# A fill ahead of each scatter in the second scan, and the scatters two step numbers later

### Which function is being tuned?

```
xp = einsum('ntd,dh->nth', x, Wx) + b
def step(prev_h, xp_t):
    next_h = tanh(xp_t + prev_h @ Wh)
    return next_h, next_h
_, h = scan(step, h0, swapaxes(xp, 0, 1))
...
router_probs = softmax(einsum('bnc,ec->bne', h, router_w))
expert_weights, expert_idx = top_k(router_probs, 2)
out_all = gelu(h @ w1[e] + b1[e]) @ w2[e] + b2[e]      # for every expert e
out = sum over the two chosen experts of expert_weights * out_all
```

### What was edited?

GpSimd, once the step that a scatter waits for has come, first fills a scratch tile of 520 numbers a partition and waits for that fill, and then issues the scatter. Each scatter's step number is two higher (13 in place of 11), with the last one, that would be past the end, put at the end of the scan (128). The same 51 scatters stay in the scan and the same 13 behind it, where the fills keep their 128 numbers.

```diff
-        pause = sb("pause", [P, P])
+        LONG = 520
+        pause = sb("pause", [P, LONG])
...
         def scatter_step(c, k):
-            return (c + 1) * TC + 11 + 2 * k
+            return min((c + 1) * TC + 13 + 2 * k, T)
-        behind_scan = [(NCH - 2, k) for k in range(2 * JT) if scatter_step(NCH - 2, k) >= T]
+        behind_scan = [(NCH - 2, k) for k in range(3, 2 * JT)]
...
+                def rest(width=P):
+                    rests[0] += 1
+                    pool.memset(pause[:, 0:width], 0.0).then_inc(s_pause, 1)
+                    pool.wait_ge(s_pause, rests[0])
...
                     for k in range(2 * JT):
-                        if scatter_step(c, k) < T:
+                        if (c, k) not in behind_scan:
                             pool.wait_ge(s_h2, scatter_step(c, k) + 1)
+                            rest(LONG)
                             scatter(c, k)
```

More of the change, by code:

```diff
@@ L914, in fill @@
             eng.dma_start(xg_dram[bass.ds(end, P), :], pad[:, e, :]).then_inc(s_fill, 16)
-        pause = sb("pause", [P, P])
+        LONG = 520
+        pause = sb("pause", [P, LONG])
         s_pause = sem("gpsimd_paused")
         def scatter_step(c, k):
-            return (c + 1) * TC + 11 + 2 * k
-        behind_scan = [(NCH - 2, k) for k in range(2 * JT) if scatter_step(NCH - 2, k) >= T]
+            return min((c + 1) * TC + 13 + 2 * k, T)
+        behind_scan = [(NCH - 2, k) for k in range(3, 2 * JT)]
         left_over = behind_scan + [(NCH - 1, k) for k in range(2 * JT)]
         scatter_tiles = dict(zip((1, 2, 4, 5, 7, 9, 11, 13, 15, 17, 19, 21, 23), left_over, strict=True))
-        assert scatter_tiles[9] == (NCH - 1, 0) and scatter_step(NCH - 3, 2 * JT - 1) < T
+        assert scatter_tiles[9] == (NCH - 1, 0) and scatter_step(NCH - 2, 1) < T
         with nc.Block() as block:
@@ L1182, in _ @@
                 pool.tensor_copy(pad[:, :, D].bitcast(U32), padid[:]).then_inc(s_pad, 1)
+                rests = [0]
+                def rest(width=P):
+                    rests[0] += 1
+                    pool.memset(pause[:, 0:width], 0.0).then_inc(s_pause, 1)
+                    pool.wait_ge(s_pause, rests[0])
                 def step(m, scan_on, route_on):
@@ L1201, in _ @@
                 chunks(step)
[L1203 to L1208, removed]
                 def step(i, k, s, has_next, has_second):
```

### What does the profiler show before the change?

How to read it: one execution, slowest core, us unless ns; L and a number is a source line. 1 busy time by engine, 2 the same in 40 slices (tenths; PEclk the granted TensorE clock), 3 DMA queues, 4 the chain that set the end, 5 groups by cost and what they waited for, 6 DMA issues and landing times. The chain is left out here.

```text
span 714.4 us, 27247 instructions
## 1 busy us (share of the span) xinstructions
PE 592.5 (83%) x10479; PEld 449.8 (63%) x10479; DVE 435.9 (61%) x2041; ACT 392.0 (55%) x1112; POOL 404.6 (57%) x459
## 2 busy tenths in 40 slices
PE   2888888888779999999998767777767987799993
PEld 1556555555567776776766643433335977799992
DVE  1666666666557777777866325455565744355777
ACT  4666666666414555555554423222325866689883
POOL 4444555544428888898877421444443677656552
PEclk9999999999989999999999978555556999999997
DMA  7355656554596776667666033332111223222653
GB/s 256 120 208 210 225 194 224 214 207 180 222 275 181 215 205 182 192 199 197 190 174 210 4 137 106 112 122 68 36 52 38 58 81 85 71 63 73 217 176 111
DMA packets 111946, 108.73 MB, mean 152 GB/s; under 512 B 7136, under 2 KB 85472, under 8 KB 111440
## 3 DMA queue, kind: packets, MB, share of 16 engines
q1 hardware_dynamic: 107120, 97.66, 42.9%
q0 software_dynamic: 4320, 8.89, 3.7%
q10 hardware_dynamic: 384, 0.52, 0.2%
HBM read 59.43 MB, written 45.52 MB: 147 GB/s over the span
## 5 line engine op out<-in xcount | busy, mean ns | idle before, releaser
L515 POOL TENSOR_TENSOR sc<-sc,mx 128x1024 f32<-128x1024 f32 x64 | 121.0, 1897 | 46.8 <-DVE mx L673 46.8
L406 POOL TENSOR_SCALAR QD<-q_all,mask 128x128 f32<-128x128 f32 x126 | 88.5, 714 | 98.5 <-DVE pre L361 95.2
L673 DVE CUSTOM_DVE_ANT_0 sc<-banks,s2t 128x128 f32<-128x128 f32 x512 | 112.0, 286 | 43.5 <-PE banks L566 42.1
L1213 POOL DMA_INDIRECT expert_outputs<-yr,xr x71 | 75.5, 1063 | 60.6 <-issue 33.3
L1198 POOL DMA_INDIRECT expert_inputs<-rows,slotu x64 | 64.0, 1000 | 70.1 <-ACT h L1128 64.7
L731 ACT ACTIVATE PT<-banks 128x512 f32<-128x512 f32 x128 | 69.6, 596 | 60.5 <-PE banks L579 60.5
L1146 ACT ACTIVATE hid<-banks,w1b 128x128 f32<-128x128 f32 x284 | 80.7, 367 | 23.3 <-PE banks L1089 18.0
L352 DVE COPY s2stage<-banks 128x512 f32<-128x512 f32 (+1 forms) x90 | 76.6, 852 | 16.6 <-PE banks L253 16.6
L1128 ACT ACTIVATE h<-banks,bias 128x32 f32<-128x32 f32 x128 | 36.8, 287 | 87.3 <-PE banks L420 78.8
L253 PE MATMUL banks<-RK,QD 32*128 32x128 f32 x1024 | 78.5, 454 | 3.9 <-DVE s2stage L352 0.9
L1110 PE MATMUL banks<-w2b,hid 128*128 128x128 f32 x568 | 76.9, 279 | 5.7 <-ACT hid L1146 5.4
(11 more groups left out here) (145 smaller groups left out, 1065.5 us busy)
## 6 DMA issues: line engine op xcount, KB each, us to landing
s_scratch<-s2stage SPq DMA_DIRECT2D x32, 1024.0 KB, 4.8
s2t<-s_scratch SPq DMA_DIRECT2D x64, 512.0 KB, 4.8
xr<-expert_inputs SPq DMA_DIRECT2D x71, 64.5 KB
xz<-in_xz SPq DMA_DIRECT2D x8, 512.0 KB, 5.8
yb<-expert_outputs SPq DMA_DIRECT2D x16, 256.0 KB
w2all<-in_w2b SPq DMA_DIRECT2D x8, 320.0 KB
w1a<-in_w1b SPq DMA_DIRECT2D x8, 258.0 KB
k_all<-in_xT SPq DMA_DIRECT2D x1, 2048.0 KB, 10.4
```

Source lines behind the costliest of these rows:

```text
L406: op = pool.tensor_scalar(QD[G % 3][:, :, h, :], q_all[:, :, quad(G)].rearrange("p b t -> p t b"), mask[:, h:h + 1], None, ALU.mult)
L515: pool.tensor_tensor(sc[U % RING][:], sc[U % RING][:], mx[U % RING][:].unsqueeze(2).broadcast_to([P, HH, T]), ALU.subtract)\
L673: op = dve.tensor_tensor_reduce(out=sc[r][:, h, :], in0=ps[2 * (U % 2) + h // 4][:, h % 4 * T:(h % 4 + 1) * T], in1=s2t[r][:, h, :], scale ...
L1213: pool.indirect_dma_start(yg_dram, bass.IndirectOffsetOnAxis(xr[k][:, D:].bitcast(U32), 0), yr[k][:], None).then_inc(s_ys[k], 16)
```

### How long did it take before?

| | before |
|---|---|
| median time | 681.4 us (3 runs, 680.54 to 684.69) |
| span of the profiled execution | 714.4 us |
| PE busy | 592.5 us (83%) |
| DVE busy | 435.9 us (61%) |
| POOL busy | 404.6 us (57%) |
| ACT busy | 392.0 us (55%) |
| second scan, first to last tanh | 421.7 to 543.9 us |
| TensorE's granted clock, 421.4 to 545.0 us | 0.59 of full speed |

### What did the forecast say?

The prediction took the scan's recurrence between ScalarE's tanh and TensorE as the bound. Some 7 us from shorter rounds and perhaps 2 us at chunk starts gave 681.4 - 9 = 672 us, range 662 to 684 us.

### Faster or slower?

The kernel now needs 2.5% more time.

The changed kernel takes 698.4 us (median of 4 runs, 696.9 to 702.1) against 682.7 us for the kernel before in the same comparison: a ratio of 1.0252, 95% interval 1.0215 to 1.0288, so it is slower by 2.5%.

A forecast was written before the change was run, and what follows sets the result against it.

The forecast's parts named there:

- TensorE's word is held until half a microsecond behind a scatter, and 51 scatters cost some 26 us.: Scan: TensorE's signal to tanh seems held from late in a scatter until half a microsecond after; some 26 us in all.
- GpSimd's own round is about 1.85 us.: Scan: fill, hand-over, issue and scatter take about 1.85 us; two steps fall from 2.0 to that, times 51, some 7 us.
- the 2.0 us that two steps take with a hold: Scan before the change: two steps with a scatter take about 2.0 us, as TensorE's signal is held.
- the 1.48 us without one: Scan: two steps without a held signal take 1.48 us, a step being about 0.74 us.
- A fill of 520 takes 0.46 to 0.53 us.: GpSimd in the scan: a fill of 520 takes about 0.46 to 0.53 us, starting the scatter roughly 0.65 to 0.75 us later.
- The later step numbers keep two scatters from standing back to back, perhaps 2 us.: Chunk starts in the scan: two steps more let the slots be ready, separating two scatters; perhaps 2 us gained in all.
- the hold begins earlier, near 697 us: Scan: second tanh held for the whole scatter, round 2.0 to about 2.3 us, kernel near 697 us; slower by over 1%: 0.14.

### Why was the prediction wrong?

The prediction was 672 us, a gain of 9 us; the kernel takes 698.4 us against 682.7 us, a loss of 2.5%. **The main cause:** with the fill of 520 numbers GpSimd needs 1.79 us for each scatter of the scan, while the two scan steps that a scatter has take 1.35 us. It falls behind, the last of its 51 scatters starts at 539.3 us in place of 514.8 us, and its first scatter of expert outputs at 540.7 us in place of 523.4 us, 17.3 us later (before, GpSimd waited 7.6 us ahead of it for its data, so 7 of the 24.5 us cost nothing). The traced span grew by 16.3 us. Taking the fills out and leaving the step numbers gave 684.3 us, shortening them to 128 numbers (a round of 1.46 us) gave 683.7 us, lengthening them to 780 (2.00 us) gave 711.4 us.

- **"TensorE's word is held until half a microsecond behind a scatter, and 51 scatters cost some 26 us."** This is the step that failed, and the sum stood on it. It was read rightly, but from a single trace, with a span of 714.4 us, beside timed runs of 680.5 to 684.7 us. A second trace of the same kernel has a span of 680.2 us, 89.8 us for the scan in place of 122.2, and tanhs 0.68 us apart across a scatter. In the first trace 50 of the scan's 127 steps took over 0.8 us, in the second 5. The gap of 33 us between span and timed median (714.4 against 681.4) was in the table ahead of the prediction and about as large as the cost that was found; it should have been taken as a sign that this cost is not in the timed time. There was nothing to win back.
- **"GpSimd's own round is about 1.85 us."** It measured 1.79 us, so this term was well sized. It was held against the wrong number, the 2.0 us that two steps take with a hold. Against the 1.48 us without one, which the prediction also gave, it would have foretold a queue of 0.37 us for each of 51 scatters, some 19 us. The queue measured 24.5 us, as two steps take 1.35 us, and some 7 of these were slack.
- **"A fill of 520 takes 0.46 to 0.53 us."** 0.55 us measured, just above that.
- **"The later step numbers keep two scatters from standing back to back, perhaps 2 us."** The step numbers alone took 684.3 us, ratio 1.0016 with an interval of 0.9990 to 1.0042: no gain.
- **The way to the other side, "the hold begins earlier, near 697 us",** has nearly the measured time, by chance. Its mechanism is not in the trace: after the change the tanhs 0.68 us apart run across the scatters, and no wait of the 0.5 us kind follows each of them. The loss came from a limit that the prediction did not list, GpSimd's rate.
- **What the prediction left out behind the scan:** that the first rows are loaded only when five chunks are scattered, that GpSimd's output scatters stand in the same queue, and that the ninth tile's rows are loaded only when the first output scatter has landed. The Trainium skill, Perfetto Trace Analysis, section "Tensor Engine Instruction (MATMUL, LD_WEIGHTS)", says that GpSimd, unlike TensorE, is strictly first in, first out; the traces agree, with all 51 scatters ahead of the first output scatter, which starts at 540.7 us though its data was there at 534.95 us. That this end of the queue counts and not only the scan's own stops was shown with a third row buffer: the scan fell from 98.7 to 88.5 us, and the kernel took 699.1 us (ratio 1.0227, 1.0169 to 1.0284).

What stays open: 1.8 of the 16.3 us lie ahead of the scan, where the code is the same. In the four kernels that lost time the scan's first tanh lay between 426.9 and 431.4 us, in the traces of the three that did not between 421.7 and 426.5 us; no run here tells whether that is chance. Why the first trace of the kernel before had the hold is open too.

### What carries over to other kernels?

Before work is added to an engine that feeds a paced loop, compare its time for one round with the loop's time for the same round: here 1.46 us against 1.35 cost nothing, as the queue of 7 us that it made just filled a wait of GpSimd behind the loop; 1.79 us cost 16. An engine that had waited for the others (30.2 us released by the tanh) turns into the bottleneck once that slack is used, and then more buffers only move the wait to where the queue must be empty. Hold a trace's span against the timed runs before reading costs from it: an excess of 32 us can be the very cost one finds.

### What did the runs show of the hardware?

- One trace in two of the unchanged kernel had the second tanh after the start of most scatters delayed by about 0.5 us, with a mean granted clock of 0.59 over the scan (421.4 to 545.0 us) and 714.4 us of span; the other had no delay, 0.91 (425.1 to 515.2 us) and 680.2 us. The lower clock alone does not make the delay: in the trace after the change the tanhs from 504.10 to 508.55 us come 0.74 us apart, at a granted clock of 0.50 (1.2 GHz), with products of 128 columns at 0.63 us as in the first trace, and none is held. At 1.00 (471 to 474 us of the second trace) a step takes 0.67 to 0.68 us. What caused the delay stays open.
- An indirect scatter of 128 rows occupies GpSimd for 0.96 us as a rule (the first ones up to 1.67). The next scatter starts 0.30 us behind it, a fill at once; a scatter that waits for a fill starts 0.28 us behind that. A scatter's data was waited for until about 2 us after its row's end (505.88 to 507.85 us and 520.21 to 522.38 us). A fill of 32-bit zeros took 0.22 us for 128 numbers a partition, 0.55 for 520 and 0.76 for 780: 0.81 to 0.84 ns for each further number.
